# Four text layers: another order of the attention units, and work of the next stages in its last steps

## The edit

The main units of the first eight batches now come first and the tail unit of these batches after them. The projection of tiles 8 to 11 moves from steps 9 and 10 to steps 7 and 8, the first group's normalisation to steps 8 and 9, its transpose from step 11 to step 10, and its first two feed-forward products to steps 11 and 12 (one of them stood in step 12 before, the other behind the attention). The tokenizer's two products move from steps 7 and 8 to steps 10 and 11. On GpSimd the addition of the output bias moves ahead of the second batch's keys, and the tail units' queries are spread after the keys of batches 7 and 11 instead of 3 and 5.

```diff
--- before.py
+++ after.py
@@ -85,11 +85,11 @@
 GATE_STEPS = {10: 1, 12: 2, 15: 3, 16: 4, 17: 5}
 
 
-TXT_SPARE = {9: (8, 2, 2), 10: (10, 2, 2)}
+TXT_SPARE = {7: (8, 2, 2), 8: (10, 2, 2)}
 ALL_SPARE = {15: (0, 2, 1), 16: (2, 2, 1), 17: (8, 2, 2), 18: (10, 2, 2), 19: (4, 2, 3)}
 
 
-TOK_STEPS = {7: 0, 8: 1}
+TOK_STEPS = {10: 0, 11: 1}
 BIAS_STEPS = {6: (0, 5), 8: (5, 5), 10: (10, 4), 12: (14, 4)}
 TOK_TILES = IMG_TILES // LAYERS
 TXT_ADDS = len(TXT_SPARE) + 2
@@ -98,7 +98,7 @@
 MAIN = 64
 TXT_TAIL, JOINT_TAIL = S_TXT - MAIN, S_TXT - MAIN + 1
 TAIL_BATCHES = B // 2
-TXT_UNITS = [("main", 0), ("main", 1), ("tail", 0), ("main", 2), ("tail", 1)] + [("main", p) for p in range(3, B // 2)]
+TXT_UNITS = [("main", p) for p in range(4)] + [("tail", 0), ("main", 4), ("main", 5), ("tail", 1), ("main", 6), ("main", 7)]
 JOINT_UNITS = [u for p in range(B // 2) for u in
                [("main", p), ("image", p)] + ([("tail", p)] if p < 2 else [])]
 N_TXT, N_JOINT = len(TXT_UNITS), len(JOINT_UNITS)
@@ -809,19 +809,18 @@
                     if b == 0:
                         pool.wait_ge(k_sb, l * NG + 1)
                     if b == 1:
-                        pool.wait_ge(k_sb, l * NG + NG)
-                    if b >= 4:
-                        pool.wait_ge(scores_psum, l * N_TXT + TXT_UNITS.index(("main", (b - 4) // 2)) + 1)
-                    spread_keys(b, T0 + b * S_TXT)
-                    if b in (3, 5):
-                        pool.wait_ge(q_sb, l * NG + NG)
-                        spread_queries((b - 3) // 2, TXT_TAIL, MAIN)
-                    if b == 7:
                         pool.wait_ge(xn_ready, norm_no(l, NG))
                         pool.wait_ge(s_row, l * 16 + 16)
                         nc.gpsimd.tensor_tensor(x_tok[:, IMG_TILES:, :], x_tok[:, IMG_TILES:, :],
                                                 row_of(row[:, R_BO:R_BO + D], TXT_TILES),
                                                 ALU.add).then_inc(bias_added, 1)
+                        pool.wait_ge(k_sb, l * NG + NG)
+                    if b >= 4:
+                        pool.wait_ge(scores_psum, l * N_TXT + TXT_UNITS.index(("main", (b - 4) // 2)) + 1)
+                    spread_keys(b, T0 + b * S_TXT)
+                    if b in (7, 11):
+                        pool.wait_ge(q_sb, l * NG + NG)
+                        spread_queries((b - 7) // 4, TXT_TAIL, MAIN)
                 for g, group in enumerate(TXT_GROUPS):
                     norm_root(pool, group, norm_no(l, NG + g + 1))
                 pool.wait_ge(tok_den, l + 1)
@@ -985,10 +984,10 @@
                 def text_beside(i):
                     if i == 1:
                         even_values(l * 4 + 4, 3)
-                    if i == N_TXT + 1:
+                    if i == N_TXT:
                         norm_out(TXT_GROUPS[0], l * (2 * NG) + (NG + 1), T2_BANKS[0],
                                  vec[:, V_G2:V_G2 + 1], vec[:, V_B2:V_B2 + 1])
-                    if i == 9:
+                    if i == N_TXT + 2:
                         act.wait_ge(tok_cap, l + 1)
                         nc.scalar.activation(exp_t[:], cap_t[:], ACT.Exp).then_inc(tok_exp, 1)
 
@@ -1205,21 +1204,25 @@
 
                     (t0, nt), j = TXT_GROUPS[g], g * FF + f
                     pe.wait_ge(hT_sb, l * (2 * NG) + (NG + g + 1))
+                    if HIDDEN_BANKS[j % 5] == 6:
+                        pe.wait_ge(tok_taken, l * 3 + 2)
                     if j >= 5:
                         pe.wait_ge(gelu_sb, l * (NG * FF) + (j - 4))
                     nc.tensor.matmul(ps[:, HIDDEN_BANKS[j % 5], 0:nt * P], w_1_t[:, f * D:(f + 1) * D],
                                      hT[:, t0 * P:(t0 + nt) * P], start=True, stop=True).then_inc(w1_psum, 1)
 
                 def hidden_first(i):
+                    if i == N_TXT:
+                        norm_transpose(pe, TXT_GROUPS[0], norm_no(l, NG + 1), T2_BANKS[0])
                     if i == N_TXT + 1:
-                        norm_transpose(pe, TXT_GROUPS[0], norm_no(l, NG + 1), T2_BANKS[0])
-                    if i == N_TXT + 2:
                         pe.wait_ge(s_w1, l * 16 + 16)
                         hidden(0, 0)
+                    if i == N_TXT + 2:
+                        hidden(0, 1)
 
                 attend_pe(pe, text_units(), Passed(l), [*TXT_SPARE, *TOK_STEPS], project, added,
                           project_second, hidden_first)
-                for what, f in FFN_ORDER[1:]:
+                for what, f in FFN_ORDER[2:]:
                     if what == "O":
                         pe.wait_ge(ctxT_sb, l * 4 + 4)
                         project_tokens(w_o_t[:], ctxT, TXT_GROUPS[f][0], TXT_GROUPS[f][1], 4).then_inc(wo_psum, 1)
@@ -1478,7 +1481,7 @@
                                                        ps[:, 6, SPARE_COL + m * P:SPARE_COL + (m + 1) * P],
                                                        tok_bn[:, m:m + 1], None, ALU.add)
                     last.then_inc(tok_taken, 1)
-                if i == 8:
+                if i == N_TXT + 1:
                     dve.wait_ge(tok_taken, l * 3 + 2)
                     nc.vector.tensor_scalar(cap_t[:], gate_t[:], EXP_CAP, None, ALU.min).then_inc(tok_cap, 1)
 
@@ -1557,8 +1560,8 @@
                 def text_beside(i):
                     if i == 1:
                         take_values(3)
+                    add_context(i)
                     tokenize(i, l)
-                    add_context(i)
 
                 def add_context(i):
 
@@ -1570,11 +1573,12 @@
                         dve.wait_ge(wo_psum, l * TXT_ADDS + (k + 1))
                         nc.vector.tensor_tensor(x_tok[:, t0:t0 + nt, :], x_tok[:, t0:t0 + nt, :],
                                                 bank_cols(6, (t0, nt), SPARE_COL), ALU.add).then_inc(x_upd, 1)
-                        take_stats((t0, nt), l * ADDS + (k + 1), i == 10)
-                    if i == 10:
+                        take_stats((t0, nt), l * ADDS + (k + 1), i == 8)
+                    if i == 8:
                         norm_moments(dve, TXT_GROUPS[0], second_norm(1))
+                    if i == 9:
+                        norm_apply(dve, TXT_GROUPS[0], second_norm(1))
                     if i == N_TXT + 1:
-                        norm_apply(dve, TXT_GROUPS[0], second_norm(1))
                         t0, nt = TXT_GROUPS[1]
                         dve.wait_ge(wo_psum, l * TXT_ADDS + 3)
                         nc.vector.tensor_tensor(x_tok[:, t0:t0 + nt, :], x_tok[:, t0:t0 + nt, :],
```

## What the kernel has to compute

```python
# image tokens (a quarter of the 8 token tiles is made in each text layer)
g = noisy_linear(x, W1); inner = noisy_linear(x, W2)
x_img = (g * tanh(softplus(g)) * inner) @ W3.T + W3_b + pos
# text layers
for l in range(4):
    h = layer_norm(x, ln1_g[l], ln1_b[l])
    q, k, v = h @ Wq[l] + bq[l], h @ Wk[l] + bk[l], h @ Wv[l] + bv[l]   # (16, 77, 8 heads, 16)
    attn = softmax(where(mask, -inf, q @ k.T * scale))                  # causal, and padding
    x = x + (attn @ v) @ Wo[l] + bo[l]
    h2 = layer_norm(x, ln2_g[l], ln2_b[l])
    x = x + gelu(h2 @ W1[l] + b1[l]) @ W2[l] + b2[l]
x_txt = layer_norm(x, lnf_g, lnf_b)
```

## Where the time went without the edit

| what | before |
|---|---|
| median of the timed runs | 634.77 us |
| the profiled execution: time, and its span | 632.25 us, 630.2 us |
| TensorE busy (matmul) | 553.0 us, 88% of the span |
| VectorE busy | 417.6 us, 66% |
| ScalarE busy | 283.2 us, 45% |
| GpSimd busy | 325.6 us, 52% |
| chain of waits that ended last, by engine | PE 67%, DVE 11%, issue 9%, POOL 8%, ACT 3% |
| mean granted TensorE clock | 0.958 |

### Profiler output for the unedited kernel

One profiled execution on the slowest core, in us unless ns is written; L12 is line 12 of the kernel. 1 busy time (PEld: TensorE's weight loads), 2 busy tenths in 40 slices (PEclk: granted clock), 3 DMA queues, 4 the chain that ended last, 5 costly groups with the idle time before them and its releaser, 6 DMA issues.

```text
span 630.2 us, 13978 instructions
## 1 busy us (share of the span) xinstructions
PE 553.0 (88%) x4892; PEld 450.2 (71%) x4892; DVE 417.6 (66%) x1143; ACT 283.2 (45%) x545; POOL 325.6 (52%) x350
## 2 busy tenths in 40 slices
PE   0589799997989899997959899957999999999996
PEld 0367577774867667775724576756989999999995
DVE  3767666684777757676682389875885666666663
ACT  3234353444435354444422466643555555555543
POOL 6566142932558243851550639854545555555553
PEclk9999899997999989998988999965999999999999
DMA  8100001000100001000010012100000000000000
GB/s 261 68 14 3 3 6 45 12 0 4 31 15 12 0 4 46 0 0 0 0 50 1 0 28 89 52 2 0 1 2 15 0 15 1 12 0 12 0 14 12
DMA packets 12037, 13.10 MB, mean 21 GB/s; under 512 B 2418, under 2 KB 10050, under 8 KB 11875
## 3 DMA queue, kind: packets, MB, share of 16 engines
q1 hardware_dynamic: 10242, 10.64, 5.7%
q10 hardware_dynamic: 1440, 1.40, 0.7%
q0 software_dynamic: 320, 0.63, 0.3%
HBM read 11.48 MB, written 1.18 MB: 20 GB/s over the span
## 4 chain that ended last, share of the span: by engine, by line
PE 67%; DVE 11%; issue 9%; POOL 8%; ACT 3%; POOLq 0%; DMA 0%; SPq 0%; DVEq 0%; ACTq 0%
PE ps L1344 8%; PE ps L1346 8%; PE ps L1345 8%; PE ps L1241 6%; PE ps L1210 5%; PE ps L475 5%; PE ps L502 3%; PE ps L519 3%; POOL k_exp L659 3%; PE ps L1372 2%; PE ps L493 2%; DVE x_norm L695 2%; POOL rstd L704 2%; PE ps L710 2%; PE ps L723 2%
## 5 line engine op out<-in xcount | busy, mean ns | idle before, releaser
L913 POOL TENSOR_TENSOR hg_lo<-qT,hg_hi 128x384 fp32r<-128x384 f32 x102 | 103.7, 1017 | 81.8 <-ACT hg_hi L1100 79.9
L659 POOL TENSOR_TENSOR k_exp<-kT,const 128x512 f32<-128x512 f32 x80 | 83.8, 1066 | 73.4 <-ACT kT L978 29.2
L1764 DVE TENSOR_TENSOR qT<-qT,ps 128x384 f32<-128x384 f32 x102 | 56.5, 554 | 55.1 <-ACT qT L1092 30.2
L1092 ACT ACTIVATE qT<-ps 128x384 f32<-128x384 f32 x102 | 50.1, 492 | 82.3 <-PE ps L1346 82.3
L1344 PE MATMUL ps<-h_hi,w_lo 128*128 (+1 forms) x204 | 70.6, 346 | 0.0
L1346 PE MATMUL ps<-h_lo,w_hi 128*128 (+1 forms) x204 | 69.5, 341 | 0.0
L1345 PE MATMUL ps<-h_hi,w_hi 128*128 (+1 forms) x204 | 69.3, 340 | 0.0
L591 ACT ACTIVATE probsT<-ps 128x512 f32<-128x512 f32 (+2 forms) x58 | 37.4, 645 | 59.3 <-PE ps L502 49.1
L702 POOL TENSOR_TENSOR veps<-mv,eps_t 128x3 f32<-128x3 f32 (+2 forms) x36 | 7.6, 210 | 106.8 <-DVE mv L688 106.7
L710 PE MATMUL ps<-const,x_norm 128*128 128x128 f32 x120 | 24.2, 329 | 42.7 <-DVE x_norm L695 41.8
L1774 DVE TENSOR_TENSOR qT<-qT,ps 128x384 f32<-128x384 f32 x96 | 53.2, 555 | 10.4 <-PE ps L1372 1.3
(11 more groups left out here) (198 smaller groups left out, 1246.5 us busy)
## 6 DMA issues: line engine op xcount, KB each, us to landing
w_stage<-in_w_exp SPq DMA_DIRECT2D x17, 192.0 KB, 2.5
w_t<-in_w SPq DMA_DIRECT2D x8, 256.0 KB, 2.7
out_tokens<-x_tok SPq DMA_DIRECT2D x6, 192.0 KB, 2.1
patches<-in_patches SPq DMA_DIRECT2D x1, 1024.0 KB, 9.8
w_qkv_t<-in_w_qkv SPq DMA_DIRECT2D x4, 192.0 KB, 2.3
row<-in_row SPq DMA_DIRECT2D x4, 192.0 KB, 3.2
x_norm<-in_pos SPq DMA_DIRECT2D x1, 576.0 KB, 9.8
masks<-in_masks SPq DMA_DIRECT2D x1, 348.5 KB, 6.2
```

The costliest lines, as they stand in the source:

```text
L659: nc.gpsimd.tensor_tensor(kview(b), kT[:, col:col + MAIN].unsqueeze(1).broadcast_to([P, NH, MAIN]), head_mask.unsqueeze(2).broadcast_to([P ...
L913: nc.gpsimd.tensor_tensor(hg_lo[:, r % 2, :], hg_t[:, r % 2, :], hg_hi[:, r % 2, :].bitcast(F32), ALU.subtract).then_inc(hglo_sb, 1)
L1764: nc.vector.tensor_tensor((hg_t if shared else su_t)[:, r % 2, :], silu_t[:, r % 2, :], ps[:, 2 + r % 2, 0:CHUNK], ALU.mult).then_inc(su_s ...
```

## Forecast, written ahead of the run

TensorE was taken as the limit up to the attention's last scores, then running dry. A gain of 3.2 us a layer, 12.8 us in all, with nothing counted for the front, gave 622 us, between 615 and 630.

## On the chip

Faster: a run takes 1.6% less time than it did.

| | before | after |
|---|---|---|
| median of the timed runs | 633.94 us (4 runs, 632.06 to 635.05) | 623.37 us (4 runs, 622.59 to 624.58) |
| the profiled execution: time, span | 632.25, 630.2 us | 624.58, 622.6 us |
| TensorE, VectorE, ScalarE, GpSimd busy | | 549.7, 418.8, 281.1, 325.8 us |
| mean granted clock | | 0.965 |

The ratio is 0.9838, 95% interval 0.9807 to 0.9869: 10.3 us less (10.6 us by the two medians). The engines do the same work; TensorE's busy time is 3.3 us shorter, while its mean granted clock rose from 0.958 to 0.965. The profiled executions differ by less (7.6 us of span): the one after is the slowest of its four, and the one before (632.25 us) lies near the low end of its runs.

A forecast was written before the change was run, and what follows sets the result against it.

The forecast's parts named there:

- The main cause: Behind the attention's last scores: TensorE runs dry, busy 2.60 of 6.00 us, as the first group's normalisation begins after step 10.
- The size of the gain in a layer: Behind the attention: third group's transpose at about 226.8 us instead of 229.98, 3.2 us a layer.
- What was lost before: Behind the last scores, each layer: 3.4 us idleness plus some 2.3 us from two slow products, 5.7 us.
- The bias of 2.91 us fits: At the front: GpSimd's bias addition fits its 6.79 us idle before the second key; counted as nothing.
- The late tokenizer result: Behind the attention: VectorE takes the tokenizer's result late, after the second group's sums, delaying the apply; no separate size.
- The rival: Late tokenizer and in-order waits keep the hole; VectorE steps or bias stretch layers about 0.8 us: 638 us; slower 0.06.
- The sum: Over all four layers: 3.2 us a layer, 12.8 us in all, giving 622 us.

## Looking back

### Why the forecast time was right, though one of its steps failed

- **The main cause, forecast and shown.** Before, TensorE ran dry behind the attention's last scores: busy 2.60 of 6.00 us, because the first group's normalisation began only after step 10. Then it ran two products at a granted clock of 0.59, in 1.96 and 1.82 us; the changed kernel runs them in 1.12 and 1.02 us. The change brings that normalisation to steps 8 and 9. With it put back to steps 10 and 11, with its projection, transpose and products late and the tokenizer's products moved earlier to make room, but the order of units and GpSimd's list as changed, the kernel took 641.36 us instead of 623.37 us, with 3.65 us idle in the same place and the clock at 0.62. The parts moved along with it are worth little by themselves: 622.31 us with the tokenizer's products early, 624.93 us with the transpose and the products late. So the early normalisation, with the projection that it needs, is what the change gains by: put back, the second and third layers are 5.3 and 4.0 us longer than in the changed kernel, and no shorter than in the kernel before.
- **The size of the gain in a layer: right.** The forecast put the third group's transpose 3.2 us earlier, by laying out durations; measured were 3.3 us, and the third and fourth layers became 3.34 and 3.17 us shorter. In the third layer 2.3 us of that are idle time of TensorE and 1.0 us is busy time. The second layer gained 4.31 us, with the same 2.3 us of idle time: the rest, 2.05 us, is busy time, since that layer had run at a mean granted clock of 0.95. This surplus was not forecast.
- **What was lost before: a term too large.** The forecast priced the two slow products at 2.3 us a layer, by 0.79 us for one at full clock. The row behind that number holds two products of 512 columns and two of 384, and one of 512 took 1.12 or 1.02 us at full clock in the changed kernel. So the slow clock cost 1.6 us there, and the hole with it 5.0 us, not 5.7 us. The 3.2 us did not rest on this.
- **"The bias of 2.91 us fits" into GpSimd's idle 6.79 us, counted as nothing: the step that failed.** It fits in the later layers: their first keys and the next keys lie 7.83 us apart before and after. It does not in the first. There VectorE works on the tokenizer's weights with both operands in SBUF, and a pair of its operations went from 1.28 to 3.91 us beside the bias; TensorE waited 6.22 instead of 2.96 us and restarted at a granted clock of 0.52. The front lost 4.4 us, which took away all that the first layer gained behind it (75.16 to 75.45 us). With the bias moved late the kernel took 618.19 us, 5.2 us less than the changed kernel and 15 us below the kernel before; the first layer's share of it is 2.8 us. With the bias early but behind the first queries it took 620.0 us.
- **The late tokenizer result: no delay where the forecast had one.** The forecast had VectorE's work on it delay the second group's normalisation. In the third layer VectorE was done with it and waited 0.41 us for GpSimd's root before that normalisation. On ScalarE the late result does put an exponential, a table load of 1.28 us and a first gelu ahead of the second group's eviction, but this chain is level with another, over sums, GpSimd's root and the third group's normalisation, which is ready 51.57 us behind the keys for a transpose at 51.70 us. With the tokenizer's products in steps 5 and 6 these are 51.62 and 51.67 us, the layers took 68.8 us again and the kernel 622.31 us.
- **The rival: late work keeps the old hole open and the bias stretches each layer by about 0.8 us.** The hole did not stay: idle times of 0.88, 1.02 and 0.22 us at a granted clock of 1.00. The bias did cost time, 4.4 us at the front of one layer and none in the others.
- **Order and keys: a price the forecast did not see.** The new order of units alone took 649.39 us, 16 us above the kernel before. In its third layer, 4.9 us longer, TensorE waited 2.7 us for keys instead of 0.7 us, as GpSimd spread queries (1.64 us each) ahead of keys that were now needed sooner, and 1.3 us for a projected sum; its busy time grew by 3.1 us at a lower clock. The change also moves the queries. With them moved and the normalisation late, the second and third layers were 1.0 and 0.65 us longer than before. How much of the 16 us the queries alone explain was not tried.
- **The sum.** 12.8 us were forecast (4 layers of 3.2 us), 10.3 us measured (ratio 0.9838). The layers of the profiled executions give +0.29, -4.31, -3.34 and -3.17 us: the first layer fell 3.5 us short, and the second layer's surplus of 1.1 us, the clock's doing, made up for part by luck.

### What to carry to other kernels

Where a pipeline's last steps leave the matrix engine waiting for a chain through other engines, start that chain earlier by reordering independent units; in this kernel the fillers that stood in the gap mattered far less than when the chain started. An order of units and the order in which a helper engine feeds them belong together: time each half alone. Work that moves into another engine's idle time has to be checked in every pass of a loop, the first above all, for what runs beside it on VectorE with two SBUF operands.

### What the runs showed of the hardware

**GpSimd holds VectorE's two-operand work.** Two VectorE operations on two SBUF operands took 3.91 us in all beside a GpSimd sum of 2.93 us, ending with it, and 1.27 to 1.28 us without it in four other kernels. GPSIMD Engine Reference of the Trainium skill, section "8. Key points", says that GpSimd shares its SBUF interfaces with VectorE and that they contend where a VectorE instruction has two SBUF inputs; the trace agrees. In the later layers VectorE's evictions from PSUM beside the same bias keep their lengths (0.74, 0.67 and 0.60 us, equal to before), as this timeline after shows:

```profile
173.74 0.74 DVE L1548 TENSOR_SCALAR qT<-ps,vec 128x512 f32<-128x512 f32 x1
173.99 2.90 POOL L814 TENSOR_TENSOR x_tok<-x_tok,row 128x1280 f32<-128x1280 f32 x1 [0.76 <-DVE x_norm L695]
174.41 0.67 DVE L1532 TENSOR_TENSOR v_all<-ps,row 77x512 f32<-77x512 f32 x1
175.00 0.60 DVE L1548 TENSOR_SCALAR qT<-ps,vec 128x384 f32<-128x384 f32 x1
```

**Waits of nearly one length, different clocks.** In the first layer TensorE waited 2.96 us in the kernel before and went on at full clock; with the bias late it waited 3.01 us and had a granted clock of 0.67 over the next 5.2 us; with the bias early but behind the first queries 3.63 us and 0.51, close to the lower of its levels, 1.2 GHz, over 6.5 us. TensorE: Matmul & The Clock Gate of the Trainium skill, section "Part 1: The HAM clock gate", says that the clock follows how busy the array has been recently and that the same kernel can meet the change at different points; these rows fit both. At the joint part's front, which no experiment touches, the profiled changed kernel ran a group of six matmul records in 5.08 us and later a group of 8, scores, in 1.89 us:

```profile
322.13 5.08 PE L1289 MATMUL ps<-hT,jw 128*128 128x512 f32 x6
...
347.19 1.89 PE L475 MATMUL ps<-k_exp,qT 128*64 128x256 f32 x8 [1.96 <-ACT k_joint L1028]
```

The one with the bias late ran the same groups in 4.04 and 1.08 us:

```profile
317.83 4.04 PE L1290 MATMUL ps<-hT,jw 128*128 128x512 f32 x6
...
341.84 1.08 PE L475 MATMUL ps<-k_exp,qT 128*64 128x256 f32 x8 [1.96 <-ACT k_joint L1029]
```

The wait ahead of the scores is 1.96 us in both. From the fourth layer's keys to the joint keys it is 101.00 us in the one and 99.94 us in the other, which is the difference between the two groups of six. Another 1.2 us lies in the rest of the span (280.6 and 279.4 us), where the changed kernel had a granted clock of 0.65 over the 4.9 us from these scores on and the other one 1.00. Why the clock fell in one and not in the other was not tried.
